# Spectral mixing on TensorE: three spectrum planes and accumulated halves in place of selection matmuls

### What does this kernel compute?

```python
x = x + L0_conv(_gn(x))            # deformable convolution, not touched
# layer 1, 8 images of 128 x 64 x 64, float32
xf = rfft2(_gn(x), norm='forward')
w1 = complex(w1_real, w1_imag)     # (128 in, 128 out, 32, 32)
w2 = complex(w2_real, w2_imag)
top = einsum('bixy,ioxy->boxy', xf[:, :, :32, :32], w1)
bot = einsum('bixy,ioxy->boxy', xf[:, :, -32:, :32], w2)
# top and bottom corners into a zeroed spectrum, the rest stays zero
x = x + irfft2(out_fft, s=(64, 64), norm='forward')
```

### What was edited?

The scaled spectrum is kept in three planes, minus imaginary, real and imaginary. For each mode one matmul with (real, imaginary) streams the 64 real weight columns and a second with (minus imaginary, real) streams the 64 imaginary ones into the same 64 columns of PSUM, accumulating, so that the complex product is complete there. The copy by VectorE has 256 columns in place of 512. Two 128x128 transposes follow for each slot, and ScalarE copies and reorders the 32 useful columns of each slot (it copied 256 columns once for 8 slots). ScalarE makes the third plane with a negated scale. The order of modes in the weights is changed on the host, their bytes are the same. The selection table and its load are gone; the turned channels have two PSUM banks.

```diff
-        xs = [sb(f"xs{i}", [128, 2, KX, 2, B]) for i in range(2)]
-        ys = [sb(f"ys{i}", [128, 4, 2, CO]) for i in range(3)]
+        xs = [sb(f"xs{i}", [128, 2, KX, 3, B]) for i in range(2)]
+        ys = [sb(f"ys{i}", [128, 2, 128]) for i in range(3)]
...
-            sp.dma_start(turn_sel[:], c_turn).then_inc(s_sel, 16)
...
+                    act.activation(xs[y % 2][:, :, :, 0, b], src[:, :, b, 1], ACT.Identity, scale=minus[:, b:b + 1]).then_inc(s_he, 1)
...
-            def channels_copied(y):
-                act.wait_ge(s_c, NU * (y + 1))
-                if y > 0:
-                    act.wait_ge(s_k, y)
-                act.activation(yt[:].rearrange("p b k -> p (b k)"), y_ps[:, 0:128 * B], ACT.Identity).then_inc(s_ce, 1)
+            def channels_copied(y, u):
+
+                n = NU * y + u
+                act.wait_ge(s_c, n + 1)
+                if u == 0 and y >= 2:
+                    act.wait_ge(s_k, y - 1)
+                src = y_ps[n % 2][:, 0:256].rearrange("p (k s) -> p k s", s=32)[:, :, 0:2 * B].rearrange("p k (r b) -> p k r b", b=B)
+                dst = yt[y % 2][:, :, 16 * u:16 * u + 16].rearrange("p b (k r) -> p k r b", r=2)
+                act.activation(dst, src, ACT.Identity).then_inc(s_ce, 1)
...
-                dve.tensor_copy(ys[n % 3][:].rearrange("p q r o -> p (q r o)"), m_ps[n % 3][:]).then_inc(s_y, 1)
+                dve.tensor_copy(ys[n % 3][:].rearrange("p q o -> p (q o)"), m_ps[n % 3][:, 0:256]).then_inc(s_y, 1)
...
-                for k in range(MODES):
-                    q, j = divmod(k, 4)
-                    ins = pe.matmul(m_ps[n % 3][32 * j:32 * j + 2 * B, q * C:(q + 1) * C],
-                                    xs[y % 2][:, y2, k0 + k].rearrange("p r b -> p (r b)"),
-                                    ring[n % RING][:, C * k:C * (k + 1)], start=True, stop=True)
+                for q in range(4):
+                    for r in range(2):
+                        for j in range(4):
+                            ins = pe.matmul(m_ps[n % 3][32 * j:32 * j + 2 * B, q * CO:(q + 1) * CO],
+                                            xs[y % 2][:, q % 2, 8 * u + 4 * (q // 2) + j, 1 - r:3 - r].rearrange("p r b -> p (r b)"),
+                                            ring[n % RING][:, C * (4 * q + j) + CO * r:C * (4 * q + j) + CO * (r + 1)],
+                                            start=(r == 0), stop=(r == 1))
...
-                for q in range(4):
-                    for r in range(2):
-                        at = 2 * (k0 + 4 * q)
-                        ins = pe.matmul(dst[:, :, at:at + 8], ys[n % 3][:, q, r, :], turn_sel[:, r, :], start=(r == 0), stop=(r == 1))
+                for q in range(2):
+                    ins = pe.transpose(y_ps[n % 2][:, 128 * q:128 * q + 128], ys[n % 3][:, q, :], ident[:])
                 ins.then_inc(s_c, 1)
...
-            pe.wait_ge(s_sel, 16)
```

More of the change, by code:

```diff
@@ L1134, in constants_l1, with build_l1 @@
     return {"c_fw": f(fw), "c_fh": f(fh), "c_ih": f(ih), "c_iw": f(iw)}
[L1137 to L1149, removed]
+def build_l1(nc, x1, wspec, early, spare, s_w, tables, out):
     NT = NCH * B
@@ L1165, in build_l1 @@
         ident, group, fw, fh, ih, iw = (tables[n] for n in ("ident", "group", "fw", "fh", "ih", "iw"))
-        turn_sel = sb("turn_sel", [128, 2, 8 * B])
         ring = early + [sb(f"weights{n}", [128, MODES * C])[:] for n in range(len(early), RING)]
@@ L1173, in build_l1 @@
         xt, ct = spare[0:2], spare[2]
-        yt, yk = sb("yt", [128, B, 128]), sb("yk", [128, B, 128])
-        xs = [sb(f"xs{i}", [128, 2, KX, 2, B]) for i in range(2)]
-        ys = [sb(f"ys{i}", [128, 4, 2, CO]) for i in range(3)]
+        yt, yk = [sb(f"yt{i}", [128, B, 128]) for i in range(2)], sb("yk", [128, B, 128])
+        xs = [sb(f"xs{i}", [128, 2, KX, 3, B]) for i in range(2)]
+        ys = [sb(f"ys{i}", [128, 2, 128]) for i in range(3)]
         stats, mv, mva = [sb(f"stats1_{b}", [128, NCH, 6]) for b in range(B)], sb("mv1", [128, 2]), sb("mva", [128, 2, B])
-        gm, mean, scales, shift, root = sb("gm", [128, 4, B]), sb("mean", [128, B]), sb("scales", [128, B]), sb("shift", [128, B]), sb("root", [128, B])
+        gm, mean, scales, minus, shift, root = sb("gm", [128, 4, B]), sb("mean", [128, B]), sb("scales", [128, B]), sb("minus", [128, B]), sb("shift", [128, B]), sb("root", [128, B])
         banks = [ps(f"l1_ps{i}") for i in range(8)]
         xt_ps, w_ps, g_ps = banks[0:3], banks[3:7], banks[7]
-        f_ps, k_ps, m_ps, y_ps, r_ps, z_ps, idle_ps = banks[0], banks[1], banks[2:5], banks[5], banks[6][:, 0:128 * B], banks[6][:, 256:256 + 2 * HRI], banks[7]
+        f_ps, k_ps, m_ps, y_ps, r_ps, z_ps, idle_ps = banks[0], banks[0], banks[2:5], (banks[1], banks[5]), banks[6][:, 0:128 * B], banks[6][:, 256:256 + 2 * HRI], banks[7]
         t_ps, o_ps = banks[0:3], banks[3:7]
-        s_sel = sem("l1_selection_loaded")
         s_xp, s_xt, s_w1, s_wc = sem("fw_image_turned"), sem("fw_image_copied"), sem("fw_columns"), [sem(f"fw_columns_copied{i}") for i in range(2)]
         s_bn, s_ag, s_mv, s_pg, s_fin, s_rt, s_root = sem("fw_measured"), sem("fw_aggregated"), sem("fw_statistics"), sem("fw_group"), sem("fw_final_step"), sem("fw_root"), sem("fw_exponent_set")
-        s_zero, s_dc, s_mm, s_y = sem("mm_zeroed"), sem("mm_mean_removed"), sem("mm_mixed"), sem("mm_copied")
+        s_neg, s_zero, s_dc, s_mm, s_y = sem("fw_scale_negated"), sem("mm_zeroed"), sem("mm_mean_removed"), sem("mm_mixed"), sem("mm_copied")
         s_ft, s_fe, s_fh, s_he = sem("mm_columns_turned"), sem("mm_columns_copied"), sem("mm_spectra"), sem("mm_spectra_scaled")
@@ L1248, in spectra_scaled @@
                 for b in range(B):
-                    act.activation(xs[y % 2][:, :, :, :, b].rearrange("p y x r -> p y r x"), src[:, :, b], ACT.Identity,
+                    act.activation(xs[y % 2][:, :, :, 1:3, b].rearrange("p y x r -> p y r x"), src[:, :, b], ACT.Identity,
                                    scale=scales[:, b:b + 1]).then_inc(s_he, 1)
-            def channels_copied(y):
-                act.wait_ge(s_c, NU * (y + 1))
-                if y > 0:
-                    act.wait_ge(s_k, y)
-                act.activation(yt[:].rearrange("p b k -> p (b k)"), y_ps[:, 0:128 * B], ACT.Identity).then_inc(s_ce, 1)
+                    act.activation(xs[y % 2][:, :, :, 0, b], src[:, :, b, 1], ACT.Identity, scale=minus[:, b:b + 1]).then_inc(s_he, 1)
[7 more added lines that the diff above has]
+                act.activation(dst, src, ACT.Identity).then_inc(s_ce, 1)
             def modes_copied(y):
@@ L1270, in _ @@
             act.wait_ge(s_rt, 1)
+            act.wait_ge(s_neg, 1)
             spectra_scaled(0)
             for y in range(PAIRS):
[L1273 to L1282, removed]
+                for u in range(NU):
+                    if u > 0:
+                        channels_copied(y, u - 1)
+                    elif y > 0:
+                        channels_copied(y - 1, NU - 1)
+                    if u == 1 and y > 0:
+                        modes_copied(y - 1)
+                    if u == 2 and y + 1 < PAIRS:
+                        columns_copied(y + 1)
+                    if u == 3 and y > 0:
+                        rows_copied(y - 1)
+                    if u == 5 and y + 1 < PAIRS:
+                        spectra_scaled(y + 1)
+            channels_copied(PAIRS - 1, NU - 1)
             modes_copied(PAIRS - 1)
@@ L1336, in _ @@
             dve.wait_ge(s_rt, 1)
+            dve.tensor_scalar(minus[:], scales[:], -1.0, None, ALU.mult).then_inc(s_neg, 1)
             dve.tensor_tensor(shift[:], mean[:], scales[:], ALU.mult).then_inc(s_fin, 1)
             dve.wait_ge(s_fin, 6)
-            dve.wait_ge(s_he, B)
-            dve.tensor_tensor(xs[0][:, 0, 0, 0, :], xs[0][:, 0, 0, 0, :], shift[:], ALU.subtract).then_inc(s_dc, 1)
+            dve.wait_ge(s_he, 2 * B)
+            dve.tensor_tensor(xs[0][:, 0, 0, 1, :], xs[0][:, 0, 0, 1, :], shift[:], ALU.subtract).then_inc(s_dc, 1)
             for n in range(NU * PAIRS):
@@ L1365, in turn_columns @@
                 if y > 0:
-                    pe.wait_ge(s_fe, y)
+                    pe.wait_ge(s_he, 2 * B * y)
                 for i in range(2 * B):
@@ L1372, in transform_columns @@
                 pe.wait_ge(s_fe, y + 1)
-                if y > 0:
-                    pe.wait_ge(s_he, B * y)
                 for i in range(2 * B):
@@ L1382, in mix @@
                 if u == 0:
-                    pe.wait_ge(s_he, B * (y + 1))
+                    pe.wait_ge(s_he, 2 * B * (y + 1))
                 if n >= 3:
                     pe.wait_ge(s_y, n - 2)
-                y2, k0 = divmod(MODES * u, KX)
-                for k in range(MODES):
-                    q, j = divmod(k, 4)
-                    ins = pe.matmul(m_ps[n % 3][32 * j:32 * j + 2 * B, q * C:(q + 1) * C],
-                                    xs[y % 2][:, y2, k0 + k].rearrange("p r b -> p (r b)"),
```

(23 more changed lines are left out.)

### What did one profiled run look like?

How to read it: one execution, slowest core, us unless ns; L and a number is a source line. 1 busy time by engine, 2 the same in 40 slices (tenths; PEclk the granted TensorE clock), 3 DMA queues, 4 the chain that set the end, 5 groups by cost and what they waited for, 6 DMA issues and landing times.

```text
span 814.2 us, 24475 instructions; the slowest of 8 cores (802.9 to 814.2 us)
## 1 busy us (share of the span) xinstructions
PE 751.9 (92%) x11155; PEld 572.0 (70%) x11155; DVE 361.6 (44%) x519; ACT 232.8 (29%) x446; POOL 38.7 (5%) x31
## 2 busy tenths in 40 slices
PE   0958999999999999996879999899999999999998
PEld 0326677877477777866757777677777777777777
DVE  5098888867478887423512222222222222222223
ACT  0507554554165544432501111011111111111102
POOL 6130002000000000000000000000000000000000
PEclk9979999999999999998979999999999999999999
DMA  8771343344234242245989999999999999999912
GB/s 230 209 195 44 69 124 79 79 114 108 54 69 141 55 102 55 53 141 182 324 246 322 339 336 339 317 336 338 334 328 324 338 338 337 318 330 337 337 55 104
DMA packets 36719, 172.60 MB, mean 212 GB/s; under 512 B 4416, under 2 KB 13888, under 8 KB 17728
## 3 DMA queue, kind: packets, MB, share of 16 engines
q1 hardware_dynamic: 36608, 170.95, 67.6%
HBM read 163.33 MB, written 6.55 MB: 209 GB/s over the span
## 4 chain that ended last, share of the span: by engine, by line
PE 48%; DMA 4%; issue 1%; SPq 1%; ACT 0%; DVE 0%
PE l_ps L1404 16%; PE l_ps L1389 16%; PE l_ps L1436 9%; DMA turn_sel<-c_turn 4%; PE l_ps L1376 2%; PE l_ps L1368 1%; PE l_ps L1423 1%; PE l_ps L1498 1%; PE l_ps L1414 1%; SPq L1200 1%; PE l_ps L1431 0%; DVE x L1352 0%; ACT columns L1266 0%; ACT xpad L1289 0%
## 5 line engine op out<-in xcount | busy, mean ns | idle before, releaser
L1346 DVE COPY ys<-l_ps 128x512 f32<-128x512 f32 x128 | 88.5, 692 | 300.6 <-PE l_ps L1389 300.6
L1404 PEld LDWEIGHTS l_ps<-turn_sel,ys 128*64 128x64 f32 x2048 | 129.9, 138 | 34.8 <-issue 34.5
L1404 PE MATMUL l_ps<-turn_sel,ys 128*64 128x16 f32 x2048 | 142.9, 210 | 4.2 <-issue 4.1
L551 DVE TENSOR_TENSOR outer<-rowh,hat 128x768 f32<-128x768 f32 (+1 forms) x116 | 90.5, 844 | 29.3 <-PE turn_ps L716 29.3
L368 ACT ACTIVATE samp<-turn_ps 128x512 f32<-128x512 f32 x156 | 86.4, 598 | 59.4 <-PE turn_ps L716 59.4
L716 PEld LDWEIGHTS turn_ps<-table_ident,outer 128*128 128x128 f32 x624 | 71.3, 141 | 34.0 <-issue 21.2
L1436 PE MATMUL l_ps<-x,table_ident 128*128 128x256 f32 x268 | 89.0, 415 | 0.0
L716 PE MATMUL turn_ps<-table_ident,outer 128*128 128x128 f32 x624 | 84.5, 275 | 1.2 <-ACT samp L368 1.2
L1389 PE MATMUL l_ps<-weights,xs 128*4 128x128 f32 x2368 | 79.8, 273 | 1.6 <-issue 1.3
L1389 PEld LDWEIGHTS l_ps<-weights,xs 128*4 128x4 f32 x2368 | 55.9, 86 | 28.4 <-issue 27.2
L670 PE MATMUL v_ps<-samp,patch 64*64 64x144 f32 (+2 forms) x1928 | 67.2, 278 | 3.7 <-ACT val L340 1.1
(11 more groups left out here) (118 smaller groups left out, 661.7 us busy)
## 6 DMA issues: line engine op xcount, KB each, us to landing
weights<-wspec SPq DMA_DIRECT2D x74, 1024.0 KB, 18.5
patch<-xn_scratch SPq DMA_DIRECT2D x72, 256.0 KB, 5.0
xpad<-wspec SPq DMA_DIRECT2D x18, 1024.0 KB, 15.4
hat<-wspec SPq DMA_DIRECT2D x18, 1024.0 KB, 15.5
outer<-wspec SPq DMA_DIRECT2D x18, 1024.0 KB, 16.4
xn<-xq SPq DMA_DIRECT2D x16, 256.0 KB, 5.5
xn_scratch<-stage SPq DMA_DIRECT2D x16, 256.0 KB, 5.4
x<-x SPq DMA_DIRECT2D x4, 512.0 KB, 8.5
```

The source lines that it names most:

```text
L551: return dve.tensor_tensor(dst, rows[:, :, :, None].to_broadcast([128, n, WIN, WIN]), cols[:, :, None, :].to_broadcast([128, n, WIN, WIN]) ...
L1346: dve.tensor_copy(ys[n % 3][:].rearrange("p q r o -> p (q r o)"), m_ps[n % 3][:]).then_inc(s_y, 1)
L1404: ins = pe.matmul(dst[:, :, at:at + 8], ys[n % 3][:, q, r, :], turn_sel[:, r, :], start=(r == 0), stop=(r == 1))
```

### How fast was the old version?

| what | value |
|---|---|
| time, median of 3 runs (range) | 833.98 us (817.11 to 838.93) |
| span of the profiled execution, slowest core | 814.2 us (802.9 to 814.2 over the cores) |
| TensorE busy | 751.9 us, 92% |
| VectorE busy | 361.6 us, 44% |
| ScalarE busy | 232.8 us, 29% |
| HBM read | 163.33 MB |

### What did the forecast say?

Weight loads (3.2 us) were to bound the kernel, with TensorE's slot at about 2.65 us. The last mixing near 774 in place of 793.06 us, with the same tail, made the span 19 us shorter: 815 us from 834, range 797 to 855.

### What happened to the run time?

Change in run time: +5.5%.

The changed kernel takes 858.44 us (857.59 to 860.27, 4 runs), the kernel before 833.78 us (817.11 to 838.93, 4 runs). The ratio is 1.0547, 95% interval 1.0506 to 1.0588: slower by 5.5%. Three of the four runs of the kernel before were slow ones, in which some cores show a lower granted clock and the time is longer; the ratio leaves such runs out, the medians (1.03) do not, and further down the lowest times are compared.

What follows compares the result with a forecast made beforehand.

Steps and rivals of the forecast that it cites:

- The mixing was put at 1.15 us: TensorE, mixing of one slot: 64 records of 64 columns at 18 ns each (13 streaming, 5 beside it), 1.15 us.
- two transposes at 0.54: TensorE, each slot: two transposes at about 0.27 us each replace the selection matmuls of 1.04 us.
- the slot at about 2.65: TensorE, mixing stage: a slot with its share of the transforms falls from 2.99 to about 2.65 us, below the loads.
- The strongest way to a slower kernel: Mixing on TensorE: each weight load and matmul stays at 31 ns; slot 3.45 us, about 885 us; slower by over 2%: 0.26.
- a middle case of 25 ns: Mixing on TensorE: each weight load and matmul pair takes 25 ns, and the time stays near 838 us.
- So the loads set the end.: Mixing stage: weight loads, 3.2 us per 1.05 MB, outlast TensorE's slot; last mixing near 774 us in place of 793.06.
- The wait for the selection table: Before the mixing: the wait of 7.95 us goes, and the last weight load lands 2 to 3 us earlier than 776.

### Why was the prediction wrong?

It forecast 815 us, faster by 2.3%, with a range up to 855; measured were 858.44 us against 833.78, a ratio of 1.0547 (1.0506 to 1.0588).

**The main cause.** In the mixing stage TensorE waits for its own instructions. They come by DMA in pieces of 16 KB, 126 matmul records with their weight loads, while the spectral weights are loaded. The kernel before has 53 records a slot (32 of mixing, 16 of selection, 2 of the clock matmul, 2.75 of the transforms), so with 2.99 us a slot a piece lasts 7.1 us. The changed kernel has 71 (64, 2, 2, 2.75), and at the 2.17 us that its work on TensorE takes a piece lasts only 3.9 us. Under the weight loads a piece takes longer than that, as the trace's DMA records show: from a resumption of TensorE to the start of the next move 4.1 us in the median and 5.0 or more in one of ten, the move 0.96, and 1.40 until TensorE goes on, some 6.5 us. So it stops at most of the seams 126 records apart, 49 times and for 108 us between 420 and 820 us (9 times and 6.9 us before, up to 780 us), and a slot takes 3.40 us. The mixing stage took 431.4 us in place of 380.1 on the slowest cores. With the later weight loads left out and TensorE's work unchanged the kernel took 705.11 us, a slot 2.17 us, and the piece cycle fell to 3.8 us. With the kernel before changed only so that each mixing matmul is two of half the width, it took 927.11 us against 817.29; about half of what its mixing stage lost is stops, the other half matmuls at a lower granted clock.

The Trainium skill, page "Runtime: NRT & Kernel Launch", section "Instruction fetch mechanics", says that the instruction memory is refilled in 16 KiB blocks of 256 instructions by a DMA queue of the sequencer, and that crossing a block is "mostly hidden". The trace agrees with the block (1.80 MB in 110 pieces, stops 252 counted instructions apart). It is nearly hidden in the kernel before (6.9 us of stops) and not in this one (108 us), so here the measurement decides.

**Step by step.**

- *The mixing was put at 1.15 us, two transposes at 0.54, the slot at about 2.65.* The direction was right and the sizes were too high: 1.01 and 0.27 us, and 2.17 us for the slot in the run of the changed kernel without its later weight loads.
- *The strongest way to a slower kernel was put as a pair of weight load and matmul that never gets below 31 ns, which gave 885 us, and a middle case of 25 ns, 838 us.* It named the wrong mechanism. A record of 64 columns took 1.01 us / 64 = 16 ns, with four column groups in turn. (Its slot of 3.45 us also has terms that add up to 3.48, which changes nothing here.) The Trainium skill, page "TensorE: Matmul & The Clock Gate", section "Wait — 56ns, not 53.3ns?", has a floor of about 25 ns from start to start; these matmuls, which go to four column groups in turn, ran below it, and the measurement decides.
- *"So the loads set the end."* This is the step that failed. The sum knew two limits for a slot, the work of TensorE (2.65 us) and the weight loads (3.2 us), and let the slower of the two set the end. The third, TensorE's own instructions, was left out, though the page before lists their queue (91 pieces) and though the slot's count of records grew by a third. With half the mixing matmuls left out, so that the count was down to 39, the loads did set the end: the chain ran through the weight loads, the last mixing began at 768.38 us where the forecast had put it near 774, and the lowest time was 791.06 us against 817.29, 26 us less where 19 were forecast.
- *The wait for the selection table, 7.95 us, goes.* It went: the first mixing starts at 404.71 us in place of 412.93. The slower slots take back far more.
- *The clock was not spoken of.* The granted clock fell from 0.98 to 0.94 over the span, and from 1.00 to 0.87 in the windows of the mixing. It comes with the stops: without the later loads the same matmuls and transposes ran at 1.00, and the kernel before ran at 1.00 under the same loads. It is a second part of the loss. The stage is 155.5 us longer than in the run without the later loads (127 slots of 1.22 us); 107 us of it is idle time of TensorE and 48.5 us longer work on the same matmuls (the mixing took 1.66 us for 51 records after a stop, 1.01 us for 64 otherwise). The busy times behind this split are modelled by the profile, and no run changed the clock by itself.

What stays open is what a piece of instructions waits for before it moves, and which property of the weight loads makes it wait: their size, their rows of 8 KB or the number in flight. The Trainium skill, page "DMA: Bandwidth & Descriptors", section "Queues, rings and completion order", says that each DMA engine takes turns between its queues packet by packet, which would let a fetch wait for whole packets of weights. The traces fit in that the move itself stays at about 1.0 us and only its start is late; the packet as the cause was not tried.

### What carries over to other kernels?

Count TensorE's instructions, not only its columns: divide the time of a stretch by its matmul records, and compare what 126 records last with the spacing of the instruction pieces that the trace shows under the same DMA load (here one came every 6.3 us at 300 GB/s, and every 3.8 us with the DMA engines nearly free, where TensorE's own work set the pace). Many small matmuls that look free next to a saturated stream of loads are paid for in instruction traffic, and a stage near that line, as the kernel before was with 7.1 us of work for a piece, may gain from fewer and wider matmuls, which no run here tried. The sign to look for is idle time put down to "issue" that comes back after a fixed count of records, in the middle of work with all its inputs there.

### What did the runs show of the hardware?

- TensorE stopped every 126 float32 matmul records (252 instructions with their weight loads) or a multiple of that, and went on 1.1 to 1.6 us after a 16 KB move of the instruction queue had ended.
- Such a move takes about 1 us with or without other traffic, but its start came later after a resumption the more was moved beside it (medians after the stops of the slowest core): 1.3 us with 4 GB/s, 2.7 us with 256, 4.1 us with 300 (3.4 to 3.7 on the seven other cores), and 5.0 us in the kernel before with 331 GB/s.
- 64 matmul records of 64 columns with 4-column operands, in turn over four column groups, took 1.01 us, 16 ns each, and two 128x128 transposes 0.27 us, against 1.03 us for the 16 records of the selection matmuls.
- A low granted clock showed no cost where the chain ran through the loads and TensorE had slack: 0.84 between 420 and 660 us, in the kernel with half the mixing, which was the fastest of those with all loads.
